# A software-pipelined macaron block: where the small tiled products of the attention stand, and in which order the weights are set up

## The chip, the cores and the metric

One core of a Trainium2 chip runs the whole program. The metric is the device time of one execution in microseconds. The engines, which run side by side and meet at semaphores, are TensorE (PE: matrix products, with PEld for its weight loads), VectorE (DVE), ScalarE (ACT), GpSimd (POOL) and SyncE (SP, which issues most DMAs). TensorE writes to PSUM, eight banks of 128 partitions by 2 KB; the others evacuate it.

## The reference, cut to what matters

`x` is (8, 1024, 256), all fp32. A feed-forward part, a linear attention, and the same feed-forward part again:

```python
x = x + 0.5 * ffn(layernorm(x))
x = x + attn(layernorm(x))
x = x + 0.5 * ffn(layernorm(x))

def ffn(x):                       # time mixing with the token before
    xr = mu_r * x + (1 - mu_r) * x_prev
    xk = mu_k * x + (1 - mu_k) * x_prev
    return sigmoid(xr @ W_r.T) * (relu(xk @ W_k.T)**2 @ W_v.T)

def attn(x):                      # 16 query heads, 4 key/value heads of 16
    q = x @ Wq + bq
    k, v = (x @ Wk + bk) @ Wc @ We, (x @ Wv + bv) @ Wc @ We
    qf, kf = elu(q) + 1, elu(k) + 1
    o = (qf . cumsum(kf x v)) / (qf . cumsum(kf) + 1e-6)     # causal, by head
    y = x + o @ Wo + bo
    return layernorm(y) * gamma + beta
```

## The kernel before

The work is cut into 32 steps. A step holds 128 consecutive tokens of two sequences (`p` = 0, 1), so eight steps run through a pair of sequences, and the state of the linear attention and the last token are carried from step to step. Within a step the causal sum is made in four chunks of 32 tokens.

Each step passes these stages. Feed-forward 1 (`f1`): statistics on DVE, factors on POOL, `normalise_x` on ACT, transposes on PE into bank T (`ffn_T`), `previous_part` on ACT (which reads bank T into `w`), two `mix` on DVE (xk, xr), products K (`ffn_K`, bank K), R (`ffn_R`, bank R) and V (`ffn_V`, bank V), with relu and square on ACT between K and V, tanh on ACT behind R, and `gate` on DVE behind R and V. POOL's `x1_sum` adds the residual. Attention: statistics, factors, `normalise_x1`, transposes (`attn_T`, bank T, evacuated as `h2T`), `kv_product` and `q_product`, biases and features (DVE, ACT), `k_transpose`, `scores` and `causal_mask`, `state_growth` and `mask_state`, `attend_chunks`, `attend_last_chunk` and `attend_states` into bank B, `normalise_output`, `output_transpose`, `output_product` (W), residual, statistics and a second normalisation. Feed-forward 2 (`f2`) is like the first, with the same three weights.

K, R, V, W and the transposes use the whole 128 by 128 array. `q_product`, `state_growth` and the chunks are products of 128 rows by 32 columns, `attend_states` and `scores` of 64 rows by 32 columns, each at a `tile_position`, several of which run side by side: a run of such products stands for 64 instructions (8 for the growth).

The order on every engine is written out by hand, instruction by instruction: a `fill`, a `body` that is a loop over steps 8 to 31 (two steps a pass), and a `drain`. In `stage(work, lag, ...)` the lag says how many steps behind the loop's counter the work is. On PE, `left` and `d` name the evacuation that has to be over before a bank is written again, for example `A_out` (the masked scores have been read from bank A) or `tanh_f2` (bank R has been read).

SP issues the loads of x, the weights, the stores, and `place_v`, which writes v to a scratch in DRAM and reads it back in block-diagonal form (`vbd`). ACT's queue issues the loads of the key and value weights. Set-up: W_k, W_r and W_v are transposed on PE; the products `Wk Wc We` and `Wv Wc We` are made on PE (L304 to L331) and copied by DVE.

Bank use before: q in A0, growth in A1, kv in B0, the transposed k in B1, scores in A, the attention's output in B.

## Time and profile before

| | |
|---|---|
| median of three runs | 708.96 us (706.1 to 709.59) |
| the profiled execution | 709.57 us, its span 707.8 us |
| busy, share of the span | PE 95%, DVE 71%, ACT 62%, POOL 53% |
| the chain that ended last | PE 92% |

Times in rows are microseconds from the start of the span. The end of a product is modelled, so products are best read from start to start. "Busy" of PE is time with a product in flight, not the array at its peak. An idle time in brackets is the one just before that instruction on its engine, with what ended it; "issue" stands for a wait with no releaser in the profile.

### The profile page before, as it was taken

Reading aid. Unit: us, or ns where it says so; the run is one execution under the profiler, and the core shown is the slowest. Engines: PE = TensorE matmul, PEld = TensorE weight load, DVE = VectorE, ACT = ScalarE, POOL = GpSimd, SP = SyncE. Lnnn points to the kernel's source line nnn. Section 1 sums busy time; section 2 is a strip of 40 time slices with the busy share of each in tenths; the row PEclk is TensorE's granted clock in tenths of the full one; section 3 lists DMA queues with packets and bytes.
Section 4 is the critical chain, followed back from the end, with each engine's and each line's share of the span. In section 5 each row is a group of like instructions: output and inputs, shape, how many; then the busy total and the mean of one; then the engine's idle time right before and its main releaser. Section 6 shows DMA issues by size and latency. Waiting matters only on the chain.

```text
span 707.8 us, 28567 instructions
## 1 busy us (share of the span) xinstructions
PE 675.1 (95%) x11071; PEld 575.0 (81%) x11071; DVE 500.4 (71%) x1455; ACT 436.5 (62%) x1121; POOL 373.0 (53%) x705
## 2 busy tenths in 40 slices
PE   3798999999999999999999999999999999999886
PEld 3676888888888888888888888888888888887664
DVE  4347777777777777787777777777777787766772
ACT  2554666666666666766667676666666766665523
POOL 5433346654555665545556555555665545563532
PEclk9879999999999999999999999999999999999998
DMA  6100001110111110011111101111110011111101
GB/s 171 55 10 12 9 10 40 29 35 23 33 37 37 37 37 19 23 35 35 37 37 37 25 19 35 33 37 37 37 37 21 21 36 34 22 24 25 29 25 34
DMA packets 64665, 23.56 MB, mean 33 GB/s; under 512 B 46576, under 2 KB 64624, under 8 KB 64624
## 3 DMA queue, kind: packets, MB, share of 16 engines
q1 hardware_dynamic: 63760, 22.83, 13.1%
q8 instruction: 28, 0.46, 0.3%
q10 hardware_dynamic: 864, 0.16, 0.1%
q14 instruction: 13, 0.11, 0.1%
HBM read 12.36 MB, written 10.62 MB: 32 GB/s over the span
## 4 chain that ended last, share of the span: by engine, by line
PE 92%; DVE 2%; issue 2%; SPq 2%; ACT 1%; POOL 1%; DMA 0%; POOLq 0%; DVEq 0%; ACTq 0%
PE bank_V L338 16%; PE bank_R L338 16%; PE bank_K L338 15%; PE bank_B L338 12%; PE bank_A L479 9%; PE bank_T L407 6%; PE bank_B L518 5%; PE bank_A L512 5%; PE bank_B L544 3%; PE bank_A L496 2%; PE bank_B L407 2%; SPq L242 1%; PE bank_B L486 0%; SPq L239 0%; PE bank_A L328 0%
## 5 line engine op out<-in xcount | busy, mean ns | idle before, releaser
L338 PE MATMUL bank_K<-f_xk,wkT 128*128 128x256 f32 x512 | 123.5, 385 | 5.7 <-DVE f_xk L1096 5.4
L338 PE MATMUL bank_V<-wvT,f_ka 128*128 128x256 f32 x512 | 124.7, 387 | 0.0
L338 PE MATMUL bank_R<-wrT,f_xr 128*128 128x256 f32 x512 | 122.4, 383 | 0.3 <-DVE f_xr L1096 0.3
L338 PEld LDWEIGHTS bank_V<-wvT,f_ka 128*128 128x128 f32 x512 | 92.8, 191 | 22.3 <-issue 12.0
L338 PEld LDWEIGHTS bank_K<-f_xk,wkT 128*128 128x128 f32 x512 | 93.1, 192 | 18.4 <-DVE f_xk L1096 7.1
L1096 DVE SCALAR_TENSOR_TENSOR f_xk<-bank_T,muk,f_w 128x256 f32<-128x256 f32 x128 | 56.0, 479 | 70.4 <-ACT f_w L792 70.3
L338 PEld LDWEIGHTS bank_R<-wrT,f_xr 128*128 128x128 f32 x512 | 93.4, 192 | 13.4 <-DVE f_xr L1096 1.0
L789 ACT ACTIVATE f_w<-f_carry 128x8 f32 (+1 forms) x64 | 13.8, 215 | 99.9 <-PE bank_T L407 99.8
L1456 POOL TENSOR_TENSOR y_veps<-y_mv,eps_ln 128x2 f32<-128x2 f32 x32 | 6.4, 200 | 130.8 <-DVE y_mv L1064 130.7
L1486 POOL TENSOR_TENSOR x<-x_in,f_t 128x512 f32<-128x512 f32 x32 | 40.6, 1269 | 59.9 <-DVE f_t L1108 59.9
L479 PE MATMUL bank_A<-h2T,wkvq 128*32 128x128 f32 x2048 | 64.6, 279 | 0.6 <-issue 0.6
L338 PE MATMUL bank_B<-wo_p,attnT 128*128 128x256 f32 x256 | 61.0, 381 | 1.7 <-ACT attnT L845 1.7
L479 PEld LDWEIGHTS bank_A<-h2T,wkvq 128*32 128x32 f32 x2048 | 55.5, 112 | 5.4 <-issue 1.6
L1096 DVE SCALAR_TENSOR_TENSOR f_xr<-bank_T,mur,f_w 128x256 f32<-128x256 f32 x128 | 55.5, 476 | 2.9 <-ACT f_w L792 2.9
L338 PEld LDWEIGHTS bank_B<-wo_p,attnT 128*128 128x128 f32 x256 | 48.3, 190 | 9.3 <-ACT attnT L845 2.4
L1108 DVE SCALAR_TENSOR_TENSOR f_t<-f_th,bank_V 128x512 f32<-128x512 f32 x64 | 42.9, 670 | 17.1 <-issue 10.7
L1458 POOL TENSOR_TENSOR f_rstd<-f_veps,neg_half 128x2 f32<-128x2 f32 x64 | 51.4, 803 | 5.0
L792 ACT ACTIVATE f_w<-bank_T,omur 128x256 f32<-128x256 f32 x128 | 53.6, 478 | 0.0
L792 ACT ACTIVATE f_w<-bank_T,omuk 128x256 f32<-128x256 f32 x128 | 52.6, 462 | 0.0
L763 ACT ACTIVATE f_h<-x_in,f_nmr,f_rstd 128x256 f32 (+1 forms) x64 | 34.9, 593 | 27.1 <-POOL f_nmr L1467 27.1
L802 ACT ACTIVATE h2T<-bank_T 128x512 f32<-128x512 f32 x32 | 19.1, 597 | 51.7 <-PE bank_T L407 51.7
L806 ACT ACTIVATE f_relu<-bank_K 128x512 f32<-128x512 f32 x64 | 38.0, 595 | 18.9 <-PE bank_K L338 18.7
(120 smaller groups left out, 1400.1 us busy)
## 6 DMA issues: line engine op xcount, KB each, us to landing
x_in<-in_L_attn_x_dram SPq DMA_DIRECT2D x32, 256.0 KB, 2.8
out_dram<-x SPq DMA_DIRECT2D x32, 256.0 KB, 2.2
v_scratch<-vaug SPq DMA_DIRECT2D x64, 34.0 KB
vbd<-v_scratch SPq DMA_DIRECT2D x128, 16.0 KB
wk_raw<-in_L_ffn_W_k_dram SPq DMA_DIRECT2D x1, 256.0 KB, 3.8
wr_raw<-in_L_ffn_W_r_dram SPq DMA_DIRECT2D x1, 256.0 KB, 4.3
wv_raw<-in_L_ffn_W_v_dram SPq DMA_DIRECT2D x1, 256.0 KB, 4.3
wq_raw<-in_L_attn_Wq_dram SPq DMA_DIRECT2D x1, 256.0 KB, 4.1
```

The costliest lines, as they stand in the source:

```text
L338: last = mm(out_of, lhs_of(ci), rhs_of(ci), start=ci == 0, stop=ci == CI - 1)
L407: last = tr(ps[:, ci, p, :], src[:, p, ci * P:(ci + 1) * P], ident[:])
L479: last = mm(psQ[o:o + C, g, :], wkvq[:, ci, w:w + C], h2T[:, ci, p, :], start=ci == 0, stop=ci == CI - 1, skip_group_check=True, tile_posi ...
L512: last = mm(psA[j * C:(j + 1) * C, p, n], kbd[p * KV:(p + 1) * KV, n, j, :], qf[p * KV:(p + 1) * KV, q, :, n * C:(n + 1) * C], start=True, ...
L518: return mm(psO[n * C:(n + 1) * C, p, g * J:(g + 1) * J].rearrange("q j d -> q (j d)"), am[:, p, n, g, :], vbd[:, q, p, n].rearrange("q j ...
L763: last = activation(dst[:, p, :], src[:, p, :], ACT.Identity, bias=nmr[:, p:p + 1], scale=rstd[:, p:p + 1])
L792: last = activation(f.w[:, i, ci, :, 1:], ps[:, ci], ACT.Identity, scale=omu[:, ci:ci + 1])
L806: activation(f.relu[:].rearrange("q c p t -> q (c p t)"), bank_K[:, :], ACT.Relu).then_inc(f.s["relu"], 1)
L1096: last = v.scalar_tensor_tensor(out=f.mixed[name][:, q, ci], in0=ps[:, ci], scalar=mu[:, ci:ci + 1], in1=f.w[:, i, ci, :, 0:P], op0=ALU.mu ...
L1108: v.scalar_tensor_tensor(out=f.t1[:], in0=f.th[:], scalar=1.0, in1=psV, op0=ALU.add, op1=ALU.mult).then_inc(f.s["t1"], 1)
L1458: g_.tensor_tensor(rstd[:], veps[:], neg_half[:], ALU.pow).then_inc(s[names[1]], 1)
L1486: g_.tensor_tensor(x1[:, q], x_in[:, k % NT], f1.t1[:], ALU.add).then_inc(f1.s["y"], 1)
```

## The change

q is written to bank R, the growth to bank K, kv to A0 and the transposed k to A1. In the body of PE, q, growth, both parts of attend and the scores follow one another; the lags of the stages change with it, on all engines. Each of the three big weights has a semaphore of its own; mu is loaded on ACT's queue ahead of the key and value weights; these are transposed right behind W_k, and the kv weight products stand behind the first `ffn_T`. W_v's transpose is evacuated by ACT. POOL no longer waits for all weights; those who use one wait for it. Fill and drain are written anew for the new lags (left out below, but for the beginning of PE's fill); of the bodies of ACT, DVE and POOL the new order is shown, the old one stands in the printed kernel.

```diff
-        psQ = bank_A0.rearrange("q (g t) -> q g t", g=G)
-        psKV = bank_B0[:, 0:4 * KV].rearrange("q (p n) -> q p n", p=2)
-        psKT = bank_B1[:, 0:P]
-        psS = bank_A1[:, 0:NC * VW]
+        psQ = bank_R[:, :].rearrange("q (g t) -> q g t", g=G)
+        psKV = bank_A0[:, 0:4 * KV].rearrange("q (p n) -> q p n", p=2)
+        psKT = bank_A1[:, 0:P]
+        psS = bank_K[:, :][:, 0:NC * VW]
...
             load(0, x_first[0])
-            for dst, src in ffn_loads:
-                sp_eng.dma_start(dst, src, allow_slow_non_contiguous=True).then_inc(ffn_loaded, 16)
+            for (dst, src), loaded in zip(ffn_loads, w_loaded):
+                sp_eng.dma_start(dst, src).then_inc(loaded, 16)
             load(1, x_first[1])
-            for dst, src in loads:
-                sp_eng.dma_start(dst, src, allow_slow_non_contiguous=True).then_inc(w_loaded, 16)
-            for k in range(2, EARLY):
+            sp_eng.dma_start(wq_raw[:], Wq.rearrange("(o q) c -> q o c", q=P)).then_inc(q_loaded, 16)
+            load(2, x_first[2])
+            load(3, x_first[3])
+            for dst, src in row_loads:
...
+            for dst, src in bq_loads:
...
+            load(4, x_first[4])
+            for dst, src in wo_loads:
...
+            for k in range(5, EARLY):
                 load(k, x_first[k])
...
+                store_half(0)
+                if has(k - 2):
+                    sp_eng.wait_ge(A["Dp"], upto(k - 2))
+                store_half(1)
                 sp_eng.wait_ge(v_out[q], 32 * (k // 2 + 1))
...
-            LOAD, PLACE, STORE = 0, 3, 7
+            LOAD, PLACE, STORE = 0, 2, 7
...
             pe.wait_ge(consts, 1)
-            pe.wait_ge(ffn_loaded, FFN_ALL)
...
+            idle_products(bank_K[:, 0:P], ident[:], ident[:], 8)
...
+            weight_transposes(0, wk_raw, bank_K)
+            pe.wait_ge(kv_loaded, KV_ALL)
+            for n, raw in enumerate((kraw, vraw)):
...
+            weight_transposes(1, wr_raw, bank_R)
+            weight_transposes(2, wv_raw, bank_V)
...
             def fill():
                 ffn_T(0, 0, f1, psT1, nothing, 0)
+                compressor_product()
+                kv_weight_products()
+                ffn_R(0, 0, f1, nothing, 0)
                 ffn_K(0, 0, f1, nothing, 0)
                 ffn_T(1, 1, f1, psT1, mixed_f1, -1)
-                ffn_R(0, 0, f1, nothing, 0)
                 ffn_V(0, 0, f1, nothing, 0)
...
@@ PE @@
             def body(stage):
-                stage(ffn_R, 2, f1, tanh_f2, -4)
-                stage(ffn_T, 5, f2, psT2, h2T_out, 2)
-                stage(ffn_V, 2, f1, gate_f2, -4)
-                stage(attend_chunks, 4, kv_out, 1, kT_out, 1)
-                stage(scores_ready, 3, q_out, 0, S_out, -1)
-                stage(attend_last_chunk, 4)
-                stage(attend_states, 4)
-                stage(scores, 3)
-                stage(ffn_T, 1, f1, psT1, mixed_f2, -4)
-                stage(ffn_K, 5, f2, relu_f1, 3)
                 stage(output_transpose, 4, O_out, 0)
-                stage(ffn_R, 5, f2, tanh_f1, 3)
+                stage(ffn_V, 1, f1, gate_f2, -5)
                 stage(output_product, 4, O_out, 0)
-                stage(attn_T, 2, mixed_f1, 1)
-                stage(ffn_K, 1, f1, relu_f2, -4)
-                stage(kv_product, 2, W_out, -2)
-                stage(q_product, 2, A_out, -1)
-                stage(state_growth, 3, A_out, 0)
-                stage(ffn_V, 5, f2, gate_f1, 3)
-                stage(k_transpose, 2, oT_out, -2)
+                stage(ffn_T, 0, f1, psT1, mixed_f2, -5)
+                stage(ffn_K, 5, f2, S_out, 2)
+                stage(ffn_R, 5, f2, tanh_f1, 4)
+                stage(k_transpose, 2, A_out, -1)
+                stage(ffn_K, 0, f1, relu_f2, -5)
+                stage(attn_T, 1, mixed_f1, 1)
+                stage(ffn_V, 5, f2, gate_f1, 4)
+                stage(kv_product, 1, A_out, -2)
+                stage(q_product, 1, tanh_f2, -4)
+                stage(state_growth, 2, relu_f1, 2)
+                stage(attend_chunks, 3, W_out, -1, oT_out, -1)
+                stage(scores_ready, 2, kv_out, 1, kT_out, 0)
+                stage(attend_last_chunk, 3)
+                stage(attend_states, 3)
+                stage(scores, 2)
+                stage(ffn_T, 4, f2, psT2, h2T_out, 3)
+                stage(ffn_R, 0, f1, q_out, -1)
...
@@ ACT @@
+            for dst, src in mu_loads:
+                nc.scalar.dma_start(dst, src, allow_slow_non_contiguous=True).then_inc(mu_loaded, 16)
             for dst, src in kv_loads:
...
+                if f is f1 and isinstance(k, int) and k == 0:
+                    act.wait_ge(wT_done, 3)
+                    activation(wvT[:].rearrange("q c d -> q (c d)"), bank_V[:, :], ACT.Copy, scale=0.25).then_inc(wv_ready, 1)
...
@@ ACT @@
             def body(stage):
+                stage(k_relu, 1, f1)
+                stage(r_tanh, 6, f2)
+                stage(k_square, 1, f1)
+                stage(block_diagonal_k, 3)
+                stage(normalise_x, 0)
+                stage(normalise_x2, 5)
+                stage(exp_k, 2)
+                stage(mask_v, 2)
+                stage(previous_part, 5, f2, psT2)
+                stage(evacuate_output, 4)
+                stage(r_tanh, 1, f1)
+                stage(exp_q, 2)
+                stage(previous_part, 0, f1, psT1)
+                stage(k_relu, 5, f2)
+                stage(k_square, 5, f2)
+                stage(normalise_x1, 1)
+                stage(evacuate_h2T, 1)
...
@@ DVE @@
             def k_bias(k, q):
...
+                if has(k - 1):
+                    dve.wait_ge(A["kf"], upto(k - 1))
...
@@ DVE @@
             def body(stage):
+                stage(mix, 6, f2, psT2, "xk", 0, muk, "kp")
+                stage(mix, 6, f2, psT2, "xr", 1, mur, "rp")
+                stage(gate, 2, f1)
+                stage(attention_residual, 5)
+                stage(x1_statistics, 2)
+                stage(mix, 1, f1, psT1, "xk", 0, muk, "kp")
+                stage(mix, 1, f1, psT1, "xr", 1, mur, "rp")
+                stage(y_statistics, 5)
+                stage(centre_y, 5)
+                stage(x_statistics, 0)
+                stage(x2_sum, 5)
+                stage(x2_statistics, 5)
+                stage(q_feature, 3)
+                stage(v_bias, 2)
+                stage(k_bias, 2)
+                stage(q_bias, 2)
+                stage(gate, 6, f2)
+                stage(mask_state, 3)
+                stage(normalise_output, 4)
+                stage(k_feature, 2)
+                stage(causal_mask, 3)
...
-                pool.wait_ge(w_loaded, W_ALL)
...
@@ POOL @@
             def x1_sum(k, q):
+                if has(k - 2):
+                    pool.wait_ge(A["x1b"], upto(k - 2))
...
@@ POOL @@
             def body(stage):
+                stage(y_factors, 5)
+                stage(x_factors, 0)
+                stage(x2_factors, 5)
+                stage(x1_and_beta, 3)
+                stage(x3_sum, 6)
+                stage(states, 3)
+                stage(x1_sum, 1)
+                stage(h2_and_bo, 2)
+                stage(x1_factors, 1)
```

## Rows read from the trace of the kernel before

**Rows 1.** Windows: length, then busy time by engine, granted clock, DMA share, GB/s.

```profile
0.00:12.00 12.00, 4.11 (x20) 3.97 (x20) 3.92 (x12) 2.80 (x5) 6.86 (x35) 1.00 0.67 181
0.00:63.46 63.46, 45.91 (x550) 36.59 (x550) 29.75 (x97) 27.86 (x69) 28.80 (x77) 0.89 0.26 68
174.23:194.64 20.41, 20.41 (x348) 17.66 (x346) 15.38 (x47) 13.56 (x36) 11.55 (x22) 1.00 0.13 32
623.11:683.85 60.74, 55.50 (x1053) 44.91 (x1051) 40.36 (x106) 30.60 (x79) 29.16 (x50) 1.00 0.11 25
```

**Rows 2.** Timeline of TensorE, a step of the loop: start, duration, instructions.

```profile
189.37 1.05 PE L338 MATMUL bank_B<-wkvq,h2T 128*128 128x128 f32 x8
190.36 1.96 PE L479 MATMUL bank_A<-h2T,wkvq 128*32 128x128 f32 x64
192.13 0.64 PE L496 MATMUL bank_A<-vaug,kf 128*32 128x272 f32 x8
192.70 1.99 PE L338 MATMUL bank_V<-wvT,f_ka 128*128 128x256 f32 x8
194.53 0.27 PE L486 MATMUL bank_B<-ident,kf 128*128 128x128 f32 x1
194.64 1.89 PE L338 MATMUL bank_R<-wrT,f_xr 128*128 128x256 f32 x8
196.37 0.60 PE L407 MATMUL bank_T<-ident,f_h 128*128 128x128 f32 x4
196.80 1.89 PE L338 MATMUL bank_V<-wvT,f_ka 128*128 128x256 f32 x8
198.63 1.20 PE L518 MATMUL bank_B<-vbd,am 128*32 128x68 f32 x64
...
201.50 0.66 PE L407 MATMUL bank_T<-ident,f_h 128*128 128x128 f32 x4
...
207.61 0.60 PE L407 MATMUL bank_T<-ident,h 128*128 128x128 f32 x4
```

**Rows 3.** Timeline of TensorE in the fill: growth with q behind it.

```profile
86.34 0.67 PE L496 MATMUL bank_A<-vaug,kf 128*32 128x272 f32 x8
86.83 1.93 PE L479 MATMUL bank_A<-h2T,wkvq 128*32 128x128 f32 x64
```

**Rows 4.** Timelines of ScalarE, VectorE and GpSimd in that step.

```profile
202.28 0.21 ACT L789 ACTIVATE f_w<-f_carry 128x8 f32 x1 [2.65 <-PE bank_T L407]
...
205.57 1.09 ACT L763 ACTIVATE h<-x,a_nmr,a_rstd 128x256 f32<-128x256 f32 x2
...
200.41 0.68 DVE L1108 SCALAR_TENSOR_TENSOR f_t<-f_th,bank_V 128x512 f32<-128x512 f32 x1
...
202.67 0.75 DVE L1059 BATCH_NORM_STATS2 a_stats<-x 128x6 f32<-128x256 f32 x2 [0.28 <-POOL x L1486]
...
203.98 0.88 DVE L1096 SCALAR_TENSOR_TENSOR f_xk<-bank_T,muk,f_w 128x256 f32<-128x256 f32 x2 [0.27 <-ACT f_w L792]
...
201.31 1.27 POOL L1486 TENSOR_TENSOR x<-x_in,f_t 128x512 f32<-128x512 f32 x1 [1.62 <-DVE f_t L1108]
...
205.00 0.19 POOL L1467 TENSOR_TENSOR a_nmr<-a_negm,a_rstd 128x2 f32<-128x2 f32 x1
```

**Rows 5.** Timeline of GpSimd in the start.

```profile
15.64 0.27 POOL L1464 TENSOR_TENSOR f_negm<-f_mv,neg_one 128x2 f32<-128x2 f32 x1 [2.04 <-DMA wo_p<-in_L_attn_Wo_dram]
```

**Rows 6.** Timeline of TensorE in the start.

```profile
21.99 2.50 PE L338 MATMUL bank_V<-wvT,f_ka 128*128 128x256 f32 x8
...
34.56 1.97 PE L328 MATMUL bank_A<-wce,kvrawT 64*128 64x64 f32 x8
...
37.83 2.08 PE L338 MATMUL bank_B<-wkvq,h2T 128*128 128x128 f32 x8 [0.45 <-DVE bv_rep L1054]
...
43.41 2.04 PE L338 MATMUL bank_K<-f_xk,wkT 128*128 128x256 f32 x8
```

**Rows 7.** DMA issues: size and time from issue to landing.

```profile
bvc<-in_L_attn_bv_dram ACTq DMA_DIRECT2D x1, 0.2 KB, 4.2
```

More of the change, by code:

```diff
@@ L296, in _, with idle_products, weight_transposes @@
             mm, tr = nc.tensor.matmul, nc.tensor.transpose
+            def idle_products(out, weights, moving, n):
+                for _ in range(n):
+                    mm(out, weights, moving, start=True, stop=True, skip_group_check=True)
             pe.wait_ge(consts, 1)
-            pe.wait_ge(ffn_loaded, FFN_ALL)
-            for raw, bank in ((wk_raw, bank_K), (wr_raw, bank_R), (wv_raw, bank_V)):
+            idle_products(bank_K[:, 0:P], ident[:], ident[:], 8)
+            def weight_transposes(n, raw, bank):
+                pe.wait_ge(w_loaded[n], 16)
                 for ci in range(CI):
@@ L1222, in fill @@
-                q_bias(0, 0)
-                v_bias(0, 0)
-                mix(2, 0, f1, psT1, "xr", 1, mur, "rp")
+                q_feature(0, 0)
+                x_statistics(5, 1)
                 k_feature(0, 0)
-                x_statistics(4, 0)
-                q_feature(0, 0)
+                mix(3, 1, f1, psT1, "xk", 0, muk, "kp")
+                mix(3, 1, f1, psT1, "xr", 1, mur, "rp")
+                k_bias(1, 1)
+                v_bias(1, 1)
+                gate(2, 0, f1)
+                x1_statistics(2, 0)
@@ L1228, in fill @@
                 causal_mask(0, 0)
+                q_bias(1, 1)
+                q_feature(1, 1)
                 mask_state(0, 0)
-                v_bias(1, 1)
-                k_bias(1, 1)
-                mix(3, 1, f1, psT1, "xk", 0, muk, "kp")
-                gate(2, 0, f1)
+                x_statistics(6, 0)
+                gate(3, 1, f1)
+                k_feature(1, 1)
                 normalise_output(0, 0)
-                x1_statistics(2, 0)
-                q_bias(1, 1)
-                k_feature(1, 1)
@@ L1252, in fill @@
-                q_bias(2, 0)
-                mix(0, 0, f2, psT2, "xk", 0, muk, "kp")
-                q_feature(2, 0)
-                gate(3, 1, f1)
-                normalise_output(1, 1)
                 x1_statistics(3, 1)
@@ new lines, in fill @@
+                x2_sum(0, 0)
+                k_feature(2, 0)
+                x2_statistics(0, 0)
+                normalise_output(1, 1)
+                mask_state(2, 0)
+                gate(4, 0, f1)
+                k_bias(3, 1)
+                mix(0, 0, f2, psT2, "xr", 1, mur, "rp")
+                mix(0, 0, f2, psT2, "xk", 0, muk, "kp")
+                q_feature(2, 0)
+                attention_residual(1, 1)
+                v_bias(3, 1)
+                x1_statistics(4, 0)
+                y_statistics(1, 1)
@@ L1272, in fill @@
+                normalise_output(2, 0)
                 gate(0, 0, f2)
-                q_feature(3, 1)
+                mask_state(3, 1)
                 mix(1, 1, f2, psT2, "xk", 0, muk, "kp")
+                q_feature(4, 0)
+                k_bias(4, 0)
+                v_bias(4, 0)
+                attention_residual(2, 0)
                 mix(1, 1, f2, psT2, "xr", 1, mur, "rp")
-                gate(4, 0, f1)
-                normalise_output(2, 0)
-                x1_statistics(4, 0)
-                mix(5, 1, f1, psT1, "xk", 0, muk, "kp")
@@ L1286, in fill @@
                 x2_sum(2, 0)
+                mask_state(4, 0)
+                normalise_output(3, 1)
                 x2_statistics(2, 0)
[L1288 to L1292 removed]
+                k_bias(5, 1)
+                v_bias(5, 1)
+                causal_mask(4, 0)
+                k_feature(5, 1)
                 gate(1, 1, f2)
[L1294 to L1295 removed]
@@ L1328, in drain @@
+                gate(30, 0, f1)
                 attention_residual(27, 1)
+                x1_statistics(30, 0)
+                mix(31, 1, f1, psT1, "xk", 0, muk, "kp")
                 y_statistics(27, 1)
+                mix(31, 1, f1, psT1, "xr", 1, mur, "rp")
                 centre_y(27, 1)
-                k_bias(29, 1)
+                q_feature(29, 1)
                 x2_sum(27, 1)
-                v_bias(29, 1)
+                gate(26, 0, f2)
+                k_bias(30, 0)
                 x2_statistics(27, 1)
-                q_bias(29, 1)
@@ L1348, in drain @@
-                y_statistics(28, 0)
-                mix(31, 1, f1, psT1, "xr", 1, mur, "rp")
+                q_bias(30, 0)
+                v_bias(30, 0)
+                normalise_output(28, 0)
+                mask_state(29, 1)
+                mix(27, 1, f2, psT2, "xk", 0, muk, "kp")
+                k_feature(30, 0)
+                causal_mask(29, 1)
+                gate(31, 1, f1)
+                attention_residual(28, 0)
+                y_statistics(28, 0)
+                x1_statistics(31, 1)
@@ L1566, in fill @@
                 x_factors(7, 1)
-                x2_factors(3, 1)
                 x1_and_beta(4, 0)
+                x3_sum(1, 1)
+                states(4, 0)
+                x1_sum(6, 0)
+                h2_and_bo(5, 1)
+                x1_factors(6, 0)
             def body(stage):
-                stage(states, 4)
-                stage(h2_and_bo, 3)
+                stage(y_factors, 5)
+                stage(x_factors, 0)
+                stage(x2_factors, 5)
+                stage(x1_and_beta, 3)
```

697 lines of the change are left out of this document (317 added, 380 removed).

## The prediction

> **What bounds the kernel now.** I first read busy time by stage [rows 1]. In one step of the loop TensorE is busy 20.41 of 20.41 us, while VectorE has 15.38, ScalarE 13.56 and GpSimd 11.55: inside the loop TensorE is the only bound, and a step is the sum of its products. The same view shows where it is not: the first 63.46 us hold 45.91 us of busy TensorE, part of it at a granted clock of 0.89 on average, and the first part of the drain (623.11 to 683.85) 55.50 of 60.74. So there are three accounts: what the products of a step cost, the holes of the start, the holes of the drain.
>
> Second, the timeline of TensorE in one step [rows 2], read from start to start, since ends are modelled. A full-array product group of 8 (K, R, V, W) takes 1.73 us: R at 194.64, the next group at 196.37. Two of them take more. V of f2, right behind the state growth, takes 192.70 to 194.53, 1.83. V of f1, right ahead of the attend chunks, takes 196.80 to 198.63, 1.83. The growth takes 0.57 there, but in the fill, where q follows it and not a full product, 0.49 (86.34 to 86.83) [rows 3]. The tiled products (q, growth, chunks, states, scores: 32 columns wide) stand in two runs a step, and each border between a run and full products costs some 0.1 us.
>
> Third, one step of the other engines [rows 4], for the time from one product to the next that depends on it.
>
> **The change, part by part.**
>
> *One run instead of two.* The new loop has V f2, kv, q, growth, chunks, states, scores, T f2. Gone are the border growth to V f2 (0.08 + 0.10) and the border V f1 to chunks (0.10, taken as 0.09). Kept are kv to q and scores to T. A step becomes 20.41 - 0.27 = 20.14 us. Counted over the whole program, the old order has 14 runs in the fill, 2 x 24 in the loop and 9 in the drain, 71; the new one 13, 24 and 7, 44. 27 x 0.27 = **-7.3 us**, 6.5 of it in the loop. Bounds: 0, if the borders come back inside the run, and 27 x 0.40 = -10.8, if kv to q, where 8 products of 128 columns take 0.99 (189.37 to 190.36) against half of 1.73, is what a whole border costs.
>
> *Does the new loop stay dense?* Put output_transpose at 0; with the durations of rows 2 the products start at: V f1 0.4, W 2.2, T f1 3.9, K f2 4.3, R f2 6.1, k_transpose 7.8, K f1 7.9, attn_T 9.6, V f2 10.1, kv 11.8, q 12.8, growth 14.5, chunks 15.0, states 16.2, scores 16.8, T f2 17.9, R f1 18.4, end 20.1. The shortest chains, from rows 4:
> - T to its own K: T at 201.50, w from 202.28, xk from 203.98 to 204.86, so 3.4 us. The loop gives 7.9 - 3.9 = 4.0 (old: 6.1). Margin 0.6.
> - V f1 to attn_T: V at 196.80 lasts 1.89; gate 0.7, GpSimd's x1_sum 1.3 (201.31), statistics 1.0 (202.67), factors 1.4 (a_nmr ends 205.19), normalise 1.1 (205.57). With the hand-overs 8.0; GpSimd's h2_and_bo (waiting for y) and ScalarE's place behind previous_part f1, relu and square add 0.6. The loop gives 9.2 (old: 196.80 to 207.61, 10.8). Margin 0.6.
> - q in bank R now waits for tanh f2, which stands behind h2T and relu f1 on ScalarE: about 11.9, q at 12.8. Margin 0.9; behind q stand growth, chunks, scores and the next T f2.
> The other new waits: R f1 (18.4) on q_bias, done at about 15.4; growth on relu f1, done at 11.5 against 14.5; K f2 on mask_state of the step before, kv on a mask a step old: 8 us and more. k_bias and q_bias wait for features that VectorE made earlier in its own order, x1_sum for a sum earlier on GpSimd: nothing. place_v now waits on SP for the last chunk of two steps before, some 2.3 us; behind it stand the vbd copies (used a step later), a store, and the next load, which has 6 us to spare. VectorE in the same walk ends its row at about 19.9 and can begin the next at 20.3, when w f2 is there. So **0** for waits, with a bound of +17.5 (the rival below). If a margin goes, the price is what is overrun, 24 times.
>
> *The start.* Now GpSimd waits for the last of the weights and resumes at 15.64 [rows 5], T of step 1 comes only after that, and the kv weight products stand on TensorE's path from 34.56 until kv at 37.83 [rows 6], 3.3 us. The change takes that wait off GpSimd and those products into a gap near 13 us. It gives something back: TensorE waits for the kv constants before the transposes of W_r and W_v and before T of step 0. The last constant takes 4.2 us to land [rows 7]; two more issues stand ahead of it on ScalarE's queue, so I take it at 9.0. Transposes then last until T at about 12, the kv products until 16; VectorE copies all of them before its first mix, so R of step 0 comes at about 18.5 and the first V ends near 26.5 instead of 24.5. From there gate, x1_sum, statistics, factors and normalise lead to attn_T at 33.5, and kv and q of step 0 are done at 38.1 at the full clock, 40.5 if they fall into the lower one as now, against 43.41. K of step 2 stands then about 2.3 us ahead, two transposes that it follows included (taken at the later of the two). Up to 63.46 the old order takes 20.05 us for products that come to 17.5 by the starts of rows 2, so it loses 2.6 more; the new order walked on finds nothing to wait for, and I leave 1.5 for what a walk does not see. 2.3 + 2.6 - 1.5 = **-3.4 us**, ends +1 and -8 (nearly half of the start's holes, 63.46 - 45.91 = 17.6, gone).
>
> The DMA queues bear on this. In the first 12 us the DMA engines moved 181 GB/s [rows 1]; when the last constant is now issued, seven 256 KB transfers stand in SP's queue instead of five. If it lands only after their bytes, that is 1.8 MB at 181 GB/s, about 11 to 12 us in place of 9, and the start loses 3 us of its gain. The Trainium skill, DMA: Bandwidth & Descriptors, section Issuing engines are not separate DMA queues, says the like: transfers issued from different engines share the same 16 DMA engines, and a second issuer saves issue time only. No run here has shown it yet.
>
> *The drain.* The new pipeline is shorter there by about 14 us of products, which the fill has taken over; that is no gain. By the same walk TensorE waits 0.2, 0.5, 2.7 (R of step 29 behind VectorE's work for step 30) and 0.4 ahead of W of step 31, 3.8 against 5.2 now, and behind that W both orders walk alike to a microsecond. Some of it I leave for what a walk does not see: **-1.0 us**, ends +1.5 and -4.
>
> *Nothing:* the 8 idle products lie in the wait for the first weight. Were that wait gone, they would cost 8 x 0.2 us.
>
> **Sum.** 709.57 (the profiled run, span 707.8 and 1.77 around it) - 7.3 - 3.4 - 1.0 = 697.9, so **698 us**. The profiled run lies 0.6 above the median of 708.96, well inside what three runs spread. 0.5% is 3.5 us, about what tells from no change here.
>
> **The rivals.**
> 1. *The front gives more.* Holes of start and drain nearly all close, both terms at their far ends: 709.6 - 7.3 - 8 - 4 = 690. For it: 17.6 and 5.2 us of holes. Against: the gate to attn_T chain remains.
> 2. *The run saves nothing.* The cost is not of borders but of a wait or a refill that goes along with the products: 709.6 - 4.4 = 705. Against: 0.49 against 0.57 for the same growth.
> 3. *The set-up is held by its constants*, by DMA as above: 698 + 3 = 701, 702 with a colder clock behind it. For it: the landing times; the page of the skill named above speaks for it.
> 4. *Slower: attn_T comes late in each step.* The chain V f1 to attn_T took, in the loop of now, from 196.80 to the end of normalise at 206.66, 9.9 us, because VectorE did both mixes ahead of the gate. The new loop gives 9.2. If it takes as long as now, TensorE waits 0.7 a step: 24 x 0.73 = 17.5, 715 us. It decides from 11.7 / 24 = 0.49 us a step on. Against: gate f1 stands behind the mixes of f2, whose input is ready 1.8 us before V f1 ends.
>
> **How the numbers follow.** Forecast 0.62 (own range 693 to 702); rival 1 0.12; rival 2 0.09; rival 3 0.09; rival 4 0.08. Faster by over 0.5% (below 705.4): the forecast, rival 1 and most of 3, 0.81. Within: rival 2 and the rest of 3, 0.11. Slower: rival 4, 0.08. The range of 690 to 706 leaves out rival 4 and the far end of rival 1.
>
> **What would show it.** A step of 20.14 us in the loop, V f2 and V f1 at 1.73, growth at 0.49, TensorE without a wait in it. A loop of 20.41 is rival 2; a wait of TensorE on h, xk or tanh once a step rival 4. In the start: kv constants near 9 us, R of step 0 near 18.5, K of step 2 near 42. I am wrong if the new loop waits in one place each step, or if the start, reordered for its middle, loses at its head more than 3.4 us.

## The result, and the profile after

The changed kernel takes 704.52 us (median; 702.65 to 707.92) against 708.9 for the kernel before: a ratio of 0.9953 (0.994 to 0.9966). The interval lies below 1, so it is faster, by 4.4 us where 11 had been forecast. Its profiled execution took 707.14 us, 2.6 above its median, with a span of 705.3 us, 2.5 under the 707.8 of before.

Where the 2.5 us come from is read first from windows cut at the borders of the loop. The first two windows below are of the kernel before, the other four of the kernel after: its fill, loop, drain and one step of the loop (columns as in [rows 1]).

```profile
0.00:131.60 131.60, 113.94 (x1677) 94.59 (x1678) 81.64 (x245) 72.23 (x182) 61.29 (x143) 0.95 0.17 41
131.60:623.11 491.51, 490.19 (x8282) 423.55 (x8281) 368.80 (x1079) 325.07 (x842) 276.61 (x505) 1.00 0.13 32
623.11:707.80 84.69, 70.96 (x1116) 56.91 (x1114) 49.93 (x132) 39.22 (x99) 35.13 (x59) 0.97 0.10 28
```

```profile
0.00:149.83 149.83, 131.12 (x2009) 110.06 (x2010) 88.22 (x269) 83.19 (x214) 71.23 (x161) 0.93 0.16 38
149.83:635.78 485.95, 484.88 (x8281) 429.95 (x8280) 366.17 (x1073) 323.16 (x836) 280.54 (x500) 1.00 0.13 32
635.78:705.30 69.52, 56.75 (x799) 45.74 (x797) 40.63 (x112) 29.66 (x74) 25.36 (x44) 0.95 0.11 31
391.82:412.02 20.20, 20.20 (x347) 17.93 (x346) 15.36 (x46) 13.52 (x35) 11.67 (x23) 1.00 0.14 33
```

The loop went from 491.51 to 485.95 us, -5.6. The drain's idle time of TensorE went from 84.69 - 70.96 = 13.7 to 69.52 - 56.75 = 12.8, -1.0. The fill, which now holds more products, went the other way. Before, it had 131.60 - 113.94 = 17.7 us without a product. After, it has 149.83 - 131.12 = 18.7, and 3.8 in which TensorE only ran idle products: 4.8 us more without work. That eats most of the other two; the remaining products of fill and drain together take 0.8 us less than before.

The step of the loop, TensorE's timeline of the kernel after (to be set beside [rows 2]):

```profile
387.92 0.64 PE L515 MATMUL bank_K<-vaug,kf 128*32 128x272 f32 x8
388.38 1.28 PE L537 MATMUL bank_B<-vbd,am 128*32 128x68 f32 x64
389.58 0.81 PE L563 MATMUL bank_B<-st,qf 64*32 64x68 f32 x60
...
393.99 1.89 PE L362 MATMUL bank_V<-wvT,f_ka 128*128 128x256 f32 x8
395.71 1.89 PE L362 MATMUL bank_B<-wo_p,attnT 128*128 128x256 f32 x8
...
403.61 1.89 PE L362 MATMUL bank_V<-wvT,f_ka 128*128 128x256 f32 x8
405.34 1.05 PE L362 MATMUL bank_A<-wkvq,h2T 128*128 128x128 f32 x8
...
408.09 0.64 PE L515 MATMUL bank_K<-vaug,kf 128*32 128x272 f32 x8
```

Both V take 1.73 from start to start (1.83 before), the growth 0.46 (0.57). The chunks take 1.20, where they took 1.12: 0.08 comes back inside the run. A step is 20.17 to 20.20 us, and TensorE waits for nothing in it.

The start, TensorE's timeline of the kernel after (to be set beside [rows 6]; the brackets hold the idle time ahead and its releaser):

```profile
10.79 0.63 PE L335 MATMUL bank_B<-ident,kraw 128*64 128x128 f32 x2 [4.34 <-DMA bvc<-in_L_attn_bv_dram]
...
20.52 3.78 PE L362 MATMUL bank_R<-wrT,f_xr 128*128 128x256 f32 x8 [2.15 <-DVE f_xr L1127]
24.10 2.83 PE L362 MATMUL bank_K<-f_xk,wkT 128*128 128x256 f32 x8
26.76 0.60 PE L431 MATMUL bank_T<-ident,f_h 128*128 128x128 f32 x4
28.27 1.99 PE L362 MATMUL bank_V<-wvT,f_ka 128*128 128x256 f32 x8 [0.91 <-ACT f_ka L840]
31.91 1.99 PE L362 MATMUL bank_K<-f_xk,wkT 128*128 128x256 f32 x8 [1.64 <-DVE f_xk L1127]
...
45.32 1.89 PE L362 MATMUL bank_K<-f_xk,wkT 128*128 128x256 f32 x8
...
56.19 0.64 PE L515 MATMUL bank_K<-vaug,kf 128*32 128x272 f32 x8
...
59.91 0.31 PE L537 MATMUL bank_B<-vbd,am 128*32 128x68 f32 x2 [2.14 <-POOL st L1555]
60.15 3.65 PE L362 MATMUL bank_R<-wrT,f_xr 128*128 128x256 f32 x8
```

The reader is to see three things. TensorE stands 4.34 us for the kv constants. R and K of step 0 take 3.58 and 2.66 us from start to start in place of 1.73. And the last chunk of step 0 waits 2.14 us for GpSimd's st, with R of step 3 behind it at 3.48 (the next product starts at 63.63). The long groups fall where the granted clock is low. Two windows of the kernel after, the stretch ahead of R of step 0 and R itself:

```profile
5.80:20.52 14.72, 7.92 (x35) 6.40 (x35) 5.96 (x23) 5.59 (x12) 6.26 (x25) 0.61 0.74 224
20.52:24.10 3.58, 3.58 (x9) 2.84 (x10) 1.08 (x4) 0.00 (x0) 2.85 (x7) 0.50 0.00 0
```

A granted clock of 0.50 is the lower of the two levels (1.2 and 2.4 GHz), and R takes twice its 1.73 us there. The clock fell in the wait for the constants: from 6.45 to 10.79, where TensorE has no product to run, it is 0.78 on average, and from 10.79 to 20.52 it is 0.50, so the transposes and the kv weight products run at the lower level too. In all, TensorE had been busy for 7.92 of the 14.72 us ahead of R. K of step 0 runs at 0.65 on average (24.10 to 26.76), R of step 3 at 0.53 (60.00 to 63.63).

The constants' DMA of the kernel after (to be set beside [rows 7]), and GpSimd's and VectorE's rows around it:

```profile
bvc<-in_L_attn_bv_dram ACTq DMA_DIRECT2D x1, 0.2 KB, 5.9
```

```profile
13.72 0.20 POOL L1495 TENSOR_TENSOR f_negm<-f_mv,neg_one 128x2 f32<-128x2 f32 x1 [7.04 <-DVE f_mv L1092]
```

```profile
11.88 0.68 DVE L1055 COPY kvrawT<-bank_B 64x512 f32<-64x512 f32 x1 [4.71 <-PE bank_B L335]
...
17.55 0.42 DVE L1066 COPY wkvq<-bank_A 128x256 f32<-128x256 f32 x1 [1.46 <-PE bank_A L352]
...
18.68 0.74 DVE L1087 BATCH_NORM_STATS2 f_stats<-x_in 128x6 f32<-128x256 f32 x2
...
19.63 0.84 DVE L1127 SCALAR_TENSOR_TENSOR f_xr<-bank_T,mur,f_w 128x256 f32<-128x256 f32 x2
```

GpSimd no longer waits for weights, yet it resumes at 13.72, only 1.9 us sooner than in [rows 5]: the statistics that it needs stand on VectorE behind a copy that waits for the same constants.

The drain, TensorE's timeline of the kernel after: R of step 29, K of step 30 and T of step 31, all of feed-forward 2.

```profile
670.03 2.77 PE L362 MATMUL bank_R<-wrT,f_xr 128*128 128x256 f32 x8 [2.69 <-DVE f_xr L1127]
...
684.69 3.68 PE L362 MATMUL bank_K<-f_xk,wkT 128*128 128x256 f32 x8 [2.41 <-DVE f_xk L1127]
...
691.76 0.66 PE L431 MATMUL bank_T<-ident,f_h 128*128 128x128 f32 x4 [1.67 <-ACT f_h L788]
```

### The profile page after: what moved, and what is told of

It is laid out like the page before. It is cut to its first block, busy times and chain, and to the rows that moved or that the text cites. A ratio compares the mean times of both kernels' runs of the same rounds, so it can differ in the third digit from the quotient of the medians.

```text
span 705.3 us, 28691 instructions
## 1 busy us (share of the span) xinstructions
PE 672.7 (95%) x11087; PEld 585.8 (83%) x11087; DVE 495.0 (70%) x1454; ACT 436.0 (62%) x1122; POOL 377.1 (53%) x705
## 4 chain that ended last, share of the span: by engine, by line
PE 92%; DVE 2%; ACT 2%; issue 1%; POOL 1%; DMA 1%; ACTq 1%; POOLq 0%; DVEq 0%
PE bank_R L362 16%; PE bank_K L362 16%; PE bank_V L362 15%; PE bank_R L498 8%; PE bank_B L362 8%; PE bank_T L431 6%; PE bank_B L537 5%; PE bank_A L531 4%; PE bank_A L362 4%; PE bank_B L563 4%; PE bank_K L515 2%; PE bank_B L431 2%; DMA bvc<-in_L_attn_bv_dram 1%; PE bank_A L505 1%; ACT f_w L817 0%
## 5 line engine op out<-in xcount | busy, mean ns | idle before, releaser
L362 PE MATMUL bank_R<-wrT,f_xr 128*128 128x256 f32 x512 | 125.8, 390 | 4.8 <-DVE f_xr L1127 4.8
L362 PE MATMUL bank_V<-wvT,f_ka 128*128 128x256 f32 x512 | 121.4, 380 | 0.9 <-ACT f_ka L840 0.9
L362 PEld LDWEIGHTS bank_R<-wrT,f_xr 128*128 128x128 f32 x512 | 97.4, 195 | 18.5 <-DVE f_xr L1127 5.4
L498 PE MATMUL bank_R<-h2T,wkvq 128*32 128x128 f32 x2048 | 62.5, 274 | 0.0
L1525 POOL TENSOR_TENSOR x<-x,f_t 128x512 f32<-128x512 f32 x32 | 40.8, 1276 | 39.6 <-DVE f_t L1137 39.6
L498 PEld LDWEIGHTS bank_R<-h2T,wkvq 128*32 128x32 f32 x2048 | 54.0, 110 | 4.4 <-issue 1.2
L1495 POOL TENSOR_TENSOR f_negm<-f_mv,neg_one 128x2 f32<-128x2 f32 x64 | 26.7, 417 | 49.7 <-DVE f_mv L1092 46.5
L847 ACT ACTIVATE f_th<-bank_R 128x512 f32<-128x512 f32 x64 | 38.2, 596 | 20.5 <-PE bank_R L362 20.5
L1533 POOL TENSOR_TENSOR h2b<-h,bo_rep 128x512 f32<-128x512 f32 x32 | 40.8, 1275 | 12.1 <-DVE y L1210 10.9
```

The lines of the kernel that those rows point to most:

```text
L362: last = mm(out_of, lhs_of(ci), rhs_of(ci), start=ci == 0, stop=ci == CI - 1)
L498: last = mm(psQ[o:o + C, g, :], wkvq[:, ci, w:w + C], h2T[:, ci, p, :], start=ci == 0, stop=ci == CI - 1, skip_group_check=True, tile_posi ...
L847: activation(f.th[:], psR, ACT.Tanh, scale=0.5).then_inc(f.s["th"], 1)
L1525: g_.tensor_tensor(x3[:, q], x2[:, q], f2.t1[:], ALU.add).then_inc(f2.s["y"], 1)
L1533: g_.tensor_tensor(h2b[:, q], h2[:], bo_rep[:].unsqueeze(1).broadcast_to([P, 2, D]), ALU.add).then_inc(A["h2b"], 1)
```

## The experiments

All times are medians; each ratio is against the kernel before on the same chip. The experiments ran on four chips, on which the kernel before took 707.3 to 709.0 us, so a difference of a microsecond or two between runs of different chips says little.

**The loop: is it the border?** One idle product is put in the loop at two places, which differ only in whether it cuts the run of tiled products.

```diff
 # e5, in attend_chunks: cuts the run
+                if not isinstance(k, int):
+                    idle_products(bank_B0[:, 0:P], ident[:], ident[:], 1)
 # e6, in kv_product: between full-array products
+                if not isinstance(k, int):
+                    idle_products(bank_A0[:, 0:P], ident[:], ident[:], 1)
```

> One idle full-array product of 128 columns stands between the growth and the chunks in the loop, 24 times; it leaves the results alone. Such a product takes 0.21 to 0.24 us from start to start (the seven at 3.69 us take 1.70). Theory, the loop gained 5.55 us because one run of tiled products replaces two: the product brings the borders back, so a step takes 20.17 + 0.22 + 0.24 = about 20.6 us, V f2 stays at 1.73, the loop is some 11 us longer and the whole 715 to 716. Rival, the 0.23 us a step come with something else that the new order or the new banks brought: only the product's own time is added, 20.4 us a step, 5 us in all, 709 to 710.

> The control for the run before: the same idle product, but ahead of the kv products, between full-array products, so that no border is added. Both theories expect its own time alone, 0.21 to 0.24 us a step: 20.4 us, 5 us in all, 709 to 710. The difference between the two kernels is the price of cutting the run once: 5 to 6 us in 24 steps by the theory of the borders, 0 by the rival.

Measured: e5 717.98 us, ratio 1.0129 (1.0096 to 1.0162); e6 710.25, 1.0022 (1.0003 to 1.0042). TensorE's timeline of e5, then of e6 (the idle product is the row of L316):

```profile
392.26 0.64 PE L515 MATMUL bank_K<-vaug,kf 128*32 128x272 f32 x8
392.83 0.49 PE L316 MATMUL bank_B<-ident 128*128 128x128 f32 x2
393.25 1.30 PE L537 MATMUL bank_B<-vbd,am 128*32 128x68 f32 x64
...
413.00 0.64 PE L515 MATMUL bank_K<-vaug,kf 128*32 128x272 f32 x8
```

```profile
390.11 0.64 PE L517 MATMUL bank_K<-vaug,kf 128*32 128x272 f32 x8
...
407.54 0.38 PE L316 MATMUL bank_A<-ident 128*128 128x128 f32 x2
407.76 1.06 PE L362 MATMUL bank_A<-wkvq,h2T 128*128 128x128 f32 x8
...
410.51 0.64 PE L517 MATMUL bank_K<-vaug,kf 128*32 128x272 f32 x8
```

The product takes 0.22 us among full ones (e6, a step of 20.40) and 0.42 inside the run, where the growth ahead of it takes 0.57 again (e5, a step of 20.74). Cutting the run costs 0.34 us a step by the traces and 7.7 / 24 = 0.32 by the medians; the rival, which had no price for it, falls. The Trainium skill, TensorEngine Tiling (Array Packing), section Key Properties, says that a change of tiling mode drains TensorE; the 0.34 us agree with that, though no run shows what TensorE does in them.

**The start: four single edits of the kernel after.** e1 holds SP's second load back until the kv constants are there; e2 puts the mixes of step 0 ahead of VectorE's copies for kv; e3 puts the last chunk of step 0 later; e4 fills two waits of the head with idle products.

```diff
 # e1, SP
+            sp_eng.wait_ge(kv_loaded, KV_ALL)
             load(1, x_first[1])
 # e2, VectorE's fill; third_weights: the copies to wkvq, bk1_rep and bv_rep
-                x_statistics(2, 0)
                 mix(0, 0, f1, psT1, "xr", 1, mur, "rp")
                 mix(0, 0, f1, psT1, "xk", 0, muk, "kp")
+                third_weights()
+                x_statistics(2, 0)
 # e3, TensorE's fill
                 attend_chunks(0, 0, nothing, 0, nothing, 0)
-                attend_last_chunk(0, 0)
...
                 ffn_T(4, 0, f1, psT1, h2T_out, -2)
+                attend_last_chunk(0, 0)
 # e4, TensorE
             weight_transposes(0, wk_raw, bank_K)
+            idle_products(bank_V[:, 0:P], ident[:], ident[:], 20)
...
                 kv_weight_products()
+                pe.wait_ge(wv_ready, 1)
+                idle_products(bank_V[:, 0:P], ident[:], ident[:], 10)
```

> The changed kernel, but SP waits until the kv constants have landed before it issues the second x tile, Wq and all later loads. Theory (the head of the start is held by the constants, which landed 5.9 us after their issue because SP's transfers share the DMA engines): the last constant lands near 8 instead of 10.8, TensorE's wait ahead of the kv transposes shrinks from 4.3 to about 2 us, R of step 0 starts near 18 instead of 20.5, the whole is 2 to 3 us faster than the changed kernel (ratio to the kernel before about 0.992). Rival (the head is hidden behind a later wait, or x of steps 1 and 2 now comes late): R of step 0 moves but K of step 2 stays near 45.3, ratio 0.995 or more.

> The changed kernel, but VectorE makes the first two mixes ahead of the copies of the kv weight products and of the statistics of step 2. Theory (VectorE's order delays the first product group): the wait of R of step 0 on xr (2.15 us) goes, R of step 0 starts near 18.4, total about 2 us less (ratio about 0.9925). Rival (the products that follow run in the lower clock and wait for their own chains): K of step 2 stays within 0.5 us, ratio 0.995.

> The changed kernel, but in the fill the last chunk of step 0, which waits for the state, stands ahead of attend_states of step 0 instead of right behind the other chunks. Theory (this wait and the clock that falls with it cost the middle of the fill): the wait of 2.14 us goes and R of step 3 takes 1.8 instead of 3.5 us, K of step 4 starts near 69 instead of 72.8, total 3 to 4 us less (ratio about 0.990). Rival (those behind wait anyway for the gate and the masks): the time turns up as waits of the next products, ratio 0.994 or more.

> The changed kernel with 20 idle products of 128 columns behind the transposes of W_k and 10 ahead of R of step 0, in TensorE's waits there. Theory (the lower clock of the first two product groups costs 2.8 us: R 3.58 and K 2.66 against 1.73 each): both run in 1.7 to 2 us, total 2 to 3 us less (ratio about 0.992). Rival (these groups are followed by waits for other engines, which take the time back, or the idle products overrun the wait): ratio 0.995.

Measured: e1 701.63 us, 0.9904 (0.9877 to 0.993); e2 700.73, 0.9899 (0.9866 to 0.9932); e3 699.04, 0.9854 (0.9832 to 0.9876); e4 702.66, 0.992 (0.9891 to 0.9948). In e1 the wait for the constants falls from 4.34 to 1.57 us, R of step 0 starts at 18.08 and K of step 2 at 41.84 in place of 45.32: its theory held. In e2 R of step 0 starts at 17.31 in place of 20.52, K of step 2 at 41.12. TensorE's timeline of e1, then of e2:

```profile
8.34 0.64 PE L336 MATMUL bank_B<-ident,kraw 128*64 128x128 f32 x2 [1.57 <-DMA bvc<-in_L_attn_bv_dram]
```

```profile
17.31 3.26 PE L362 MATMUL bank_R<-wrT,f_xr 128*128 128x256 f32 x8 [0.56 <-DVE f_xr L1130]
```

In e3, whose head is that of the kernel after, the wait for st is gone, and R of step 3, at 57.79, takes 1.83 us to the next start in place of 3.48 (TensorE's timeline of e3):

```profile
57.79 1.99 PE L362 MATMUL bank_R<-wrT,f_xr 128*128 128x256 f32 x8
```

By the medians e3 gains 5.5 us on the kernel after. In its trace the loop starts 4.6 us sooner (145.23 against 149.83), of which the wait is 2.14 and R of step 3 is 3.48 - 1.83 = 1.65. That execution, the slowest of e3's six, loses 1.3 us again in the drain, which lies at a lower clock (0.93 against 0.95).

In e4's profiled execution R and K of step 0 take 1.73 us each and the loop starts at 141.4 in place of 149.8, yet its median is 2 us better, no more: that execution, at a granted clock of 1.0 throughout, was the fastest of its six (698.24 to 707.13; mean clocks 0.988 to 1.0). So a hole can cost twice, as a wait and as products at the lower clock behind it, and how much falls at the lower clock changes from one execution to the next. It need not cost twice: behind the same wait for st, R of step 3 takes 1.83 us in the traces of e2 and e4.

**e8: the four together**, with 10 and 3 idle products.

> The four single edits together: kv constants ahead of the second load of x, VectorE's copies of the other weights behind the first mixes, last chunk of step 0 later, and idle products in TensorE's two waits of the head (10 and 3). If the start's holes are four separate ones, the gains add up in part: the edits alone gave 2.9, 3.8, 5.5 and 1.9 us against the changed kernel, and since the later edits also heal the low clock that the others heal, I expect the loop to start near 139 us instead of 149.8 and a time of 692 to 697. Rival, there is one bottleneck behind all four (the clock, or the arrival of x_1): then the combination is no better than the best alone, 699 to 701.

Measured 699.3 us, 0.988 (0.9849 to 0.9911), no better than e3 alone: the gains don't add, and the time is the rival's. But the fill did shrink as the first expectation had it: the loop starts at 139.17 us, 10.7 before that of the kernel after. The loop is then 1.6 us longer (487.56 against 485.95) and the drain 0.9. So the rival has the time right; its one bottleneck behind all four is not shown.

**e7: the old set-up under the new order.** SP's old order of loads with mu on it, one wait for all weights on TensorE, VectorE and GpSimd, the kv transposes, products and copies late.

```diff
             pe.wait_ge(consts, 1)
-            idle_products(bank_K[:, 0:P], ident[:], ident[:], 8)
+            for n in range(3):
+                pe.wait_ge(w_loaded[n], 16)
+            pe.wait_ge(mu_loaded, MU_ALL)
...
                 ffn_T(0, 0, f1, psT1, nothing, 0)
-                compressor_product()
-                kv_weight_products()
+                attention_weight_transposes()
                 ffn_R(0, 0, f1, nothing, 0)
                 ffn_K(0, 0, f1, nothing, 0)
                 ffn_T(1, 1, f1, psT1, mixed_f1, -1)
+                compressor_product()
...
+    # first in kv_product of step 0
+                    kv_weight_products()
```

> The changed kernel with the set-up of the kernel before: mu on SP ahead of the rest, one wait for all three weights, the kv transposes, their products and their copies after those of the big weights and behind T of step 0, GpSimd waiting for all weights; the loop, the fill's order and the drain are the new ones. Theory, the new set-up gave nothing at the head and lost a little to the landing of its constants, and the late last chunk and the low clock hold the fill anyway: 702 to 706. Rival, the new set-up is a gain by itself, some 3 us as I had predicted, and the whole loss of the start comes from the new order of the fill: 707 to 709.

Measured 700.99 us, 0.991 (0.988 to 0.9941). That is below both expectations. The new set-up, for which I had forecast a gain, costs 3.5 us by the medians and 3.0 by the ratios (whose intervals just touch). K of step 2 starts at 42.79 there, against 45.32 with the new set-up and 43.41 before [rows 6].

**e9, e12, e13: which half of the set-up?** e9 and e12 keep the semaphores per weight, the new loads and the free GpSimd, and move the kv work back behind T of step 0; VectorE again copies W_r and W_v right behind W_k, as in the kernel before. e9 left GpSimd's masks behind the factors of step 1, where the kernel after has them; e12 puts them ahead and keeps VectorE's copy of W_q behind the mixes of step 1. e13 is the complement: kv in front, old loads and waits.

```diff
 # e12 against the kernel after: TensorE's fill as in e7, and
 # VectorE's fill (attention_weights: kvrawT, wcT)
-                x_statistics(2, 0)
                 mix(0, 0, f1, psT1, "xr", 1, mur, "rp")
                 mix(0, 0, f1, psT1, "xk", 0, muk, "kp")
+                attention_weights()
+                x_statistics(2, 0)
 # GpSimd's fill
-                x_factors(1, 1)
                 attention_masks()
+                x_factors(1, 1)
```

> Half of the new set-up: a semaphore per weight, mu on ScalarE's queue, GpSimd free of the weights, the idle products and SP's new order of loads stay; the kv transposes, their products and VectorE's copies of them go back behind T of step 0, as in the kernel before. If what cost the 3.5 us (704.52 against 700.99 with the whole old set-up) is that kv weights stand in front of R of step 0, then R of step 0 comes before 17 us and the time is that of the old set-up or better, 697 to 701. Rival, the order of the transfers costs them (three loads of x, mu and kv on two queues at once, each landing later): then the time stays at 703 to 705, and R of step 0 behind 17 us.

> Semaphores per weight, the new order of loads and GpSimd free of the weights stay; the kv transposes, products and copies go back behind T of step 0, GpSimd makes its masks ahead of the factors of step 1, and VectorE copies W_q behind the mixes of step 1, so it waits for no mask. If the kv weights in front of R of step 0 are what the new set-up lost by, R of step 0 comes at 13 us, K of step 1 near 23, K of step 2 near 41 and the time is that of the old set-up or a little less: 698 to 701. Rival, the order of the transfers costs: K of step 2 behind 44 and 703 to 705, as in the changed kernel.

> The complement: the old order of loads, mu on SP, TensorE and GpSimd waiting for all weights; the kv transposes, their products and VectorE's copies stand in front of R of step 0 as in the changed kernel. If their place is the cost: R of step 0 near 19 to 20 us and 703 to 706, as slow as the changed kernel. Rival, the transfers are: kv land near 8 as before, R of step 0 near 17, and 699 to 701, as with the whole old set-up.

Measured: e9 704.95 us, 0.9958 (0.9938 to 0.9977). Its R of step 0 came at 13.08, as by the first theory, and its time was the rival's, with a wait that I had put in: VectorE stood 5.41 us for the masks (its timeline in e9).

```profile
19.94 0.49 DVE L1069 COPY wkvq<-wq_raw 128x256 f32<-128x256 f32 x2 [5.41 <-POOL vaug L1483]
```

Without that wait e12 takes 697.1 us, 0.9854 (0.9815 to 0.9892), 7.4 under the kernel after. TensorE's timeline of e12:

```profile
10.94 0.41 PE L340 MATMUL bank_B<-ident,kraw 128*64 128x128 f32 x2 [0.47 <-DMA bvc<-in_L_attn_bv_dram]
...
13.14 1.99 PE L365 MATMUL bank_R<-wrT,f_xr 128*128 128x256 f32 x8 [1.40 <-DVE f_xr L1128]
14.97 1.89 PE L365 MATMUL bank_K<-f_xk,wkT 128*128 128x256 f32 x8
16.69 0.60 PE L434 MATMUL bank_T<-ident,f_h 128*128 128x128 f32 x4
...
21.84 1.99 PE L365 MATMUL bank_K<-f_xk,wkT 128*128 128x256 f32 x8 [1.64 <-DVE f_xk L1128]
...
30.95 1.10 PE L355 MATMUL bank_A<-wce,kvrawT 64*128 64x64 f32 x8
...
37.72 3.62 PE L365 MATMUL bank_K<-f_xk,wkT 128*128 128x256 f32 x8
```

The constants land no sooner than in the kernel after (10.94 against 10.79), but nothing waits for them any more than 0.47 us. K of step 2 is 7.6 us earlier. Up to K of step 2 TensorE is idle for 9.7 us in place of 14.2 and busy for 28.0 in place of 31.1, at a mean granted clock of 0.96 in place of 0.81. The largest terms are the wait for constants, 4.34 - 0.47 = 3.9, the wait for xr, 2.15 - 1.40 = 0.75, and R and K of step 0 at the full clock, (3.58 + 2.66) - (1.83 + 1.72) = 2.7; they sum to 7.3. e12 changes kv's place, VectorE's copies and GpSimd's masks together, and no run prices them one by one.

e13 took 702.49, 0.9921 (0.9895 to 0.9948), between both expectations; its interval overlaps that of the kernel after. Its R of step 0 came at 19.11 as expected, but for another reason: VectorE's copies for kv were done at 15.0 there, and its mixes stood behind statistics that waited for GpSimd (VectorE's timeline in e13):

```profile
17.26 0.75 DVE L1086 BATCH_NORM_STATS2 f_stats<-x_in 128x6 f32<-128x256 f32 x2 [2.29 <-POOL f_nmr L1500]
```

So e13 doesn't price the place of kv under the old loads alone; that stays open. Still, the four kernels can be read side by side. With the old loads kv late gives 700.99 and K of step 2 at 42.79 (e7), kv in front 702.49 and 42.78 (e13), and the intervals of the two overlap. With the new loads kv late gives 697.1 and 37.72 (e12), kv in front 704.52 and 45.32 (the kernel after). A large cost of kv in front shows only with the new loads, where its constants land late (bvc 5.9 us after its issue, 4.2 in e13).

**e10, e11, e14: what can be had.** e10 is e7 with the late last chunk, e11 is e10 with mixes moved in VectorE's drain, e14 is e12 with both.

```diff
 # VectorE's drain
+                mix(29, 1, f2, psT2, "xr", 1, mur, "rp")
                 attention_residual(30, 0)
                 y_statistics(30, 0)
-                mix(29, 1, f2, psT2, "xr", 1, mur, "rp")
...
-                gate(29, 1, f2)
-                mix(30, 0, f2, psT2, "xr", 1, mur, "rp")
                 mix(30, 0, f2, psT2, "xk", 0, muk, "kp")
+                mix(30, 0, f2, psT2, "xr", 1, mur, "rp")
+                gate(29, 1, f2)
```

> The old set-up and the last chunk of step 0 later, which gave 3.5 and 5.5 us by themselves. If they are two causes, the late chunk takes away its wait of 2.14 us again and what the clock loses behind it: 696 to 699. If they share one cause, the low clock of the products that follow, no more than the wait goes: 699 to 701.

> The run before and two moves in VectorE's drain: mix xr of step 29 ahead of the residual of step 30, and both mixes of step 30, xk first, ahead of gate of step 29. R of step 29 waited 2.69 us for the first of them, K of step 30 2.41 us for the second. If the drain's end hangs on these two products, the first gives 2 us and the second 1 to 1.5: 2 to 3.5 us under the run before. Rival, the chain through statistics, factors and normalise of step 31 sets the end, and the moves only shift the wait to T of step 31: the same time as the run before, within 1 us.

> e12 with the last chunk of step 0 later and the two moves of mixes in VectorE's drain. The two gave 699.06 and 698.4 on the old set-up. If e12 is as good as the old set-up: 696 to 698.5, the best of all. Rival, e12's head gives its lead back in the fill, as the combination of the four edits did: 698.5 to 700.

Measured: e10 699.06 us, 0.987 (0.9839 to 0.9901), 1.9 under e7 by the medians, about the wait alone; the intervals of the two overlap. R of step 3 was at the full clock in e7's trace already (57.61 to 59.44, 1.83 us), so there was no more to heal. e11 698.4, 0.9874 (0.9845 to 0.9902): the same as e10. The waits of R of step 29 and K of step 30 are 0.54 and 0.96 where the kernel after has 2.69 and 2.41, but T of step 31 waits 4.94 in place of 1.67 for its normalise (TensorE's timeline of e11):

```profile
682.33 1.12 PE L435 MATMUL bank_T<-ident,f_h 128*128 128x128 f32 x4 [4.94 <-ACT f_h L791]
```

The rival was right: the chain of step 31 sets the end. e14, below both expectations, takes 694.79 us, 0.9819 (0.9792 to 0.9846), 1.4% under the kernel after and the best of all.

## Why the prediction missed

698 us and a range of 690 to 706 were forecast, with 0.81 on a gain of over 0.5%; 704.5 came, near the range's upper end, and by the ratio a gain of 0.47%, just short of that. **The step that failed is the start**, forecast at -3.4 us with a bound of +1. By the medians the whole change gave -4.4; without what loop and drain gave (-5.6, -1.0) the start is at about +2. By the profiled executions, whose lower clock lay worse, it is at about +4. Three of its terms failed: the landing of the constants, the place for the kv products, and "nothing to wait for" behind them.

- *One run instead of two:* right. 6.5 us were forecast in the loop, 5.6 came. The V rows fell to 1.73 and the growth to 0.46 as said, and 0.08 a step came back in the chunks, which the bound of 0 had named and the value taken had not. e5 and e6 show that borders cost this much: 0.34 us for cutting the run once.
- *Waits in the loop, 0:* right. TensorE is busy 20.20 of 20.20 us. Rival 4 is out.
- *The drain:* -1.0 forecast beside its borders, -1.0 of idle time measured, but in part by luck. R of step 29 waited 2.69 where 2.7 were walked. Ahead of W of step 31 (678.56) TensorE was idle for 3.0 us in place of 5.2, a gain larger than walked. Behind it, where both orders had been walked alike, it was idle for 9.8 in place of 8.5. And e11 shows that the wait of R of step 29 was not worth removing.
- *The start, constants at 9.0:* wrong. TensorE got them at 10.8, because bvc took 5.9 us in place of 4.2. The DMA engines moved 356 GB/s from 5.8 to 10.8 us, against 200 in the kernel before. That is rival 3; e1, which brings the constants to 8.3, gains 2.9 us, where the rival said 3. The kv loads on ScalarE's queue landed later with SP's queue fuller (kraw 5.5 us against 3.2), and so did SP's own weights (W_r 5.6 against 4.3); with SP's later loads held back in e1, bvc took 3.5. The Trainium skill, DMA: Bandwidth & Descriptors, section Issuing engines are not separate DMA queues, says that transfers of different issuers share the same 16 DMA engines and interleave. The trace agrees, by the landings just named.
- *The start, "products into a gap near 13 us":* wrong, and with the new loads the larger part. With kv behind T of step 0, R starts at 13.1, after a wait of 1.40 us (e12); with kv in front, at 20.5. So there is no gap that holds products of 3.3 us. I set the 3.3 us that the kv products take in the middle against a head that ran 2 us later by my own walk, and did not ask what the head would be with the other half of the change alone.
- *GpSimd's wait goes:* it went, but GpSimd resumes only 1.9 us sooner, because VectorE's statistics for step 1 stood behind the copy that waits for kv.
- *"The new order walked on finds nothing to wait for" up to 63.46:* wrong. I walked TensorE's row without st: the growth now stands directly ahead of the chunks, and the last chunk needs its state through VectorE's mask and GpSimd, 59.91 - 56.19 = 3.7 us from the growth. In the loop the chunks behind a growth are those of the step before, whose state is long there. In the fill growth and chunks of step 0 are of one step, and it was 2.14 us of wait and 1.65 of lower clock.
- *The clock:* I gave the lower level one place, kv and q of step 0. It came in others, the set-up products, R and K of step 0 and R of step 3, each time behind a wait; with R and K of step 0 alone it took 2.7 us.

The loop's part of the forecast stands; the start's does not. With kv late (e12) the kernel takes 697.1 us, near the 698 of the forecast, but by a head that the forecast had not described.

## What to carry to other kernels

Work that is moved into a gap brings its inputs' landing and its consumers with it: walk the head with each half of the change alone and with both together, on every queue it passes, before netting a gain against a loss. A product placed directly behind the one that makes its operand by way of two other engines needs their chain in the walk, first of all in a fill, where nothing else stands between. And keep small tiled products in one run: each further run cost 0.2 to 0.35 us here.

## What the runs showed that I had not expected

- A hole can cost more than its length: removing a wait of 2.14 us gave 5.5 us by the medians (e3) where the group behind it ran at the lower clock, 3.8 of them accounted for in the traces, and 1.9 us (e10) where it did not.
- Early in the loop TensorE has waits without a releaser, in its row of scores: 1.20 us at 157.98 and 1.10 at 180.05 in e8, 1.07 at 168.94 in the kernel after, 1.31 at 160.12 in the kernel before. What they wait for no run here shows, nor whether they grow with the holes that the fill is spared. One of them in e8's timeline of TensorE:

```profile
180.05 0.41 PE L533 MATMUL bank_A<-qf,kbd 64*32 64x128 f32 x4 [1.10 <-issue]
```
